# A two-hop graph layer on one core: products of ones ahead of the first step, and a new order of loads, sums and products

**Profile.** How to read it: one execution, slowest core, us unless ns; L and a number is a source line. 1 busy time by engine, 2 the same in 40 slices (tenths; PEclk the granted TensorE clock), 3 DMA queues, 4 the chain that set the end, 5 groups by cost and what they waited for, 6 DMA issues and landing times.

```text
span 175.2 us, 2027 instructions
## 1 busy us (share of the span) xinstructions
PE 161.5 (92%) x736; PEld 138.3 (79%) x736; DVE 84.9 (48%) x153; ACT 80.8 (46%) x156; POOL 30.2 (17%) x55
## 2 busy tenths in 40 slices
PE   0059999999999999999999999999999999999993
PEld 0048888888888888886788888888888889999992
DVE  0567678888876976955054041226312225400121
ACT  2778789999977994904235222122221222200000
POOL 1237945653055710000000000000000000000000
PEclk9999999999999999999999999999999999999999
DMA  5999999988996000000013930002300000500112
GB/s 178 402 417 414 401 412 406 372 320 295 351 308 156 4 0 0 0 0 0 4 35 80 424 129 0 2 4 82 137 0 0 0 4 18 201 0 0 53 49 98
DMA packets 8023, 25.20 MB, mean 144 GB/s; under 512 B 867, under 2 KB 2659, under 8 KB 8013
## 3 DMA queue, kind: packets, MB, share of 16 engines
q1 hardware_dynamic: 7581, 24.38, 37.8%
q10 hardware_dynamic: 432, 0.69, 1.2%
HBM read 22.14 MB, written 2.77 MB: 142 GB/s over the span
## 4 chain that ended last, share of the span: by engine, by line
PE 92%; DMA 3%; DVE 2%; POOL 1%; issue 1%; ACT 0%; SPq 0%; POOLq 0%; DVEq 0%
PE bank L541 47%; PE bank L577 45%; DMA AT<-in_adj_t_dram 3%; DVE S L390 1%; ACT g L323 0%; POOL power L249 0%; DVE y_out L491 0%; POOL S L240 0%; SPq L194 0%; DVE g_scale L424 0%; DVE base L399 0%; DVE part_sums L395 0%; DVEq L389 0%; POOLq L248 0%; POOLq L232 0%
## 5 line engine op out<-in xcount | busy, mean ns | idle before, releaser
L541 PE MATMUL bank<-g,ring 128*128 128x512 f32 (+1 forms) x352 | 82.9, 398 | 10.7 <-ACT g L323 10.7
L541 PEld LDWEIGHTS bank<-g,ring 128*128 128x128 f32 (+1 forms) x352 | 66.1, 188 | 27.1 <-issue 10.7
L577 PE MATMUL bank<-ring,z 128*128 128x468 f32 (+1 forms) x384 | 78.8, 367 | 0.0
L577 PEld LDWEIGHTS bank<-ring,z 128*128 128x128 f32 x384 | 72.2, 188 | 6.5
L335 ACT CAST ring<-AT 128x468 fp32r<-128x468 f32 (+1 forms) x33 | 18.2, 569 | 43.6 <-PE bank L577 43.6
L473 DVE TENSOR_TENSOR ring<-AT,ring 128x468 fp32r<-128x468 f32 (+1 forms) x30 | 18.2, 625 | 34.2 <-ACT ring L335 28.0
L408 DVE SCALAR_TENSOR_TENSOR S<-S,AT 128x1354 f32<-128x1354 f32 (+1 forms) x11 | 17.2, 1561 | 0.8 <-POOL S L240 0.8
L429 DVE TENSOR_TENSOR ring<-S,ring 128x1024 fp32r<-128x1024 f32 x10 | 12.3, 1226 | 6.8 <-ACT ring L312 6.8
L491 DVE TENSOR_TENSOR y_out<-bank,x_res 128x468 f32<-128x468 f32 (+1 forms) x12 | 7.0, 622 | 16.9 <-PE bank L577 16.9
L340 ACT ACTIVATE z<-bank,d_scale 128x512 fp32r<-128x512 f32 (+1 forms) x12 | 7.4, 691 | 14.1 <-PE bank L541 14.1
L312 ACT CAST ring<-S 128x1024 fp32r<-128x1024 f32 x11 | 11.4, 1035 | 1.0 <-DVE S L390 0.6
(11 more groups left out here) (42 smaller groups left out, 36.0 us busy)
## 6 DMA issues: line engine op xcount, KB each, us to landing
AT<-in_adj_t_dram SPq DMA_DIRECT2D x10, 677.0 KB, 6.6
S<-in_adj_dram SPq DMA_DIRECT2D x10, 677.0 KB, 8.5
x_in<-in_x_dram SPq DMA_DIRECT2D x11, 256.0 KB, 5.6
x_res<-in_x_t_dram SPq DMA_DIRECT2D x1, 2708.0 KB, 9.3
out_dram<-y_out SPq DMA_DIRECT2D x8, 234.0 KB, 2.2
out_dram<-y_out SPq DMA_DIRECT2D x4, 209.0 KB, 1.9
S<-in_adj_dram ACTq DMA_DIRECT2D x2, 256.0 KB, 4.4
AT<-in_adj_t_dram SPq DMA_DIRECT2D x2, 256.0 KB, 4.9
```

Source lines behind the costliest of these rows:

```text
L541: return nc.tensor.matmul(dst, stationary, rhs[0:r, parts[1], :], start=first, stop=final)
L577: last = nc.tensor.matmul(out_bank(span, j), z[0:r, k, parts[0], j * P:(j + 1) * P], both[0:r, parts[1], 0:w], start=k == 0 and parts == ( ...
```

**Timings so far.**

| | us |
|---|---|
| median of 3 runs | 177.32 |
| runs | 176.56, 177.32, 177.72 |
| profiled execution | 177.11 |
| its span, first to last instruction | 175.2 |
| TensorE busy in it | 161.5 |
| VectorE, ScalarE, GpSimd busy | 84.9, 80.8, 30.2 |

**Computes.**

```
def reference(x, adj):                  # x 1354 x 512, adj 1354 x 1354, float32
    h = relu(layernorm(x))              # over the 512 columns, eps 1e-5
    S = (adj + adj.T) * 0.5 + eye
    d = where(S.sum(1) > 0, S.sum(1) ** -0.5, 0)
    B = d[:, None] * S * d[None, :]
    return x + (adj @ B) @ h
```

**Patch.**

1. VectorE first fills a part of `g` that is written much later, 128x512, with ones; TensorE then makes 20 products of it with itself into the last bank, whose first real product starts afresh.
2. GpSimd makes the tail masks first. Then for each block it makes the powers and after them the diagonal of the next block. The diagonal of block 0 is added by VectorE.
3. For each block A is loaded ahead of A.T, and A.T has semaphores of its own: the diagonal waits for A alone, the sum for A.T and the diagonal. SP waits for x of block 0 before it goes on to block 1. Block 0 is cut at 512 and 1152, and its last piece of A.T goes last on ScalarE's queue.
4. VectorE's sum of a block is two instructions: columns up to 1024 into S, the others straight into `S_hi`, each with its own row sum; the degree adds the two. ScalarE's upper copies go, but for block 0's, which comes after the centring of block 1.
5. VectorE makes the scale ahead of the rest of S. In ScalarE's list, g of block X comes before the centring of Y.
6. From step 6 on, a step goes bank by bank, three products for each, and waits for all of its operands at its start.

```
+    WARM = 20
+    BY_KIND = 6
-    FIRST_CUTS = ((0, 512), (512, LOC), (LOC, N))
+    FIRST_CUTS = ((0, 512), (512, LOC + P), (LOC + P, N))
...
             fetch_x(0)
-            for j, (c0, c1) in enumerate(FIRST_CUTS):
+            for j, (c0, c1) in enumerate(FIRST_CUTS[:-1]):
                 sp.dma_start(AT[:, 0, c0:c1], AT_in[0:P, c0:c1]).then_inc(load_first[j], 16)
+            sp.wait_ge(load_x[0], 16)
             for b in range(1, NB + 1):
                 r = rows_of(b)
                 fetch_x(b)
-                sp.dma_start(AT[0:r, b, :], AT_in[b * P:b * P + r, :]).then_inc(load_row[b - 1], 16)
                 if b >= AROWS:
                     sp.wait_ge(rests, b - AROWS + 1)
-                    sp.wait_ge(hi_copied, b - AROWS + 1)
+                    sp.wait_ge(first_hi_copied, 1)
                 sp.dma_start(S[0:r, b % AROWS, :], A[b * P:b * P + r, :]).then_inc(load_row[b - 1], 16)
+                sp.dma_start(AT[0:r, b, :], AT_in[b * P:b * P + r, :]).then_inc(load_turned_row[b - 1], 16)
...
-                if b == 0:
-                    pool.wait_ge(eye_ready, 1)
-                    pool.wait_ge(load_first[0], 32)
-                else:
-                    pool.wait_ge(load_row[b - 1], 32)
+                pool.wait_ge(load_row[b - 1], 16)
...
-            add_diagonal(0)
-            powers(0)
-            add_diagonal(1)
-            powers(1)
-            add_diagonal(2)
             tail_masks()
-            for b in range(2, NB + 1):
-                if b + 1 <= NB:
+            pool.wait_ge(eye_ready, 1)
+            for b in range(NB + 1):
+                powers(b)
+                if b < NB:
                     add_diagonal(b + 1)
-                powers(b)
...
-                act.wait_ge(row_summed, k + 3 if k > 0 else 2)
+                act.wait_ge(row_summed, 2 * k + 2)
...
+            c0, c1 = FIRST_CUTS[-1]
+            act.dma_start(AT[:, 0, c0:c1], AT_in[0:P, c0:c1]).then_inc(load_first[-1], 16)
             x_moments(0)
             x_centre(0)
             head_row(0)
             scale_g(0)
-            copy_hi(0)
             x_moments(1)
             x_centre(1)
+            copy_first_hi()
             for n in range(1, FULL):
                 head_row(n)
-                copy_hi(n)
                 x_moments(n + 1)
                 scale_g(n)
                 x_centre(n + 1)
             head_row(X)
-            copy_hi(X)
             x_moments(Y)
+            scale_g(X)
             x_centre(Y)
-            scale_g(X)
-            copy_hi(Y)
             scale_g(Y)
...
                     if j == 0:
-                        dve.wait_ge(diag_added, 1)
+                        dve.wait_ge(eye_ready, 1)
+                        nc.vector.tensor_tensor(S[:, 0, 0:P], S[:, 0, 0:P], eye2[:, :], ALU.add
+                                                ).then_inc(first_diag_added, 1)
+                        dve.wait_ge(first_diag_added, 1)
...
-                dve.wait_ge(load_row[b - 1], 32)
-                dve.wait_ge(diag_added, b + 1)
-                nc.vector.scalar_tensor_tensor(out=S[0:r, b % AROWS, :], in0=S[0:r, b % AROWS, :], scalar=1.0,
-                                               in1=AT[0:r, b, :], op0=ALU.mult, op1=ALU.add,
-                                               accum_out=row_sum[0:r, b:b + 1]).then_inc(row_summed, 1)
-                dve.wait_ge(row_summed, b + 3)
+                dve.wait_ge(load_turned_row[b - 1], 16)
+                dve.wait_ge(diag_added, b)
+                nc.vector.scalar_tensor_tensor(out=S[0:r, b % AROWS, 0:LOC], in0=S[0:r, b % AROWS, 0:LOC], scalar=1.0,
+                                               in1=AT[0:r, b, 0:LOC], op0=ALU.mult, op1=ALU.add,
+                                               accum_out=row_sum[0:r, b, 0:1]).then_inc(row_summed, 1)
+                nc.vector.scalar_tensor_tensor(out=S_hi[0:r, b, :], in0=S[0:r, b % AROWS, LOC:N], scalar=1.0,
+                                               in1=AT[0:r, b, LOC:N], op0=ALU.mult, op1=ALU.add,
+                                               accum_out=row_sum[0:r, b, 1:2]).then_inc(row_summed, 1)
...
+            nc.vector.memset(g[:, FULL, 0, :].bitcast(f32), 1.0).then_inc(warm_ready, 1)
             add_first_rows()
...
                     rest_g(n - 1)
+                scales(n)
                 rest_row(n)
-                scales(n)
...
-                for parts in ((0, 0), (1, 0), (0, 1)):
-                    if parts == (1, 0):
+                if k < BY_KIND:
+                    order = [(i, parts) for parts in ((0, 0), (1, 0), (0, 1)) for i in range(LO)]
+                else:
+                    order = [(i, parts) for i in range(LO) for parts in ((0, 0), (0, 1), (1, 0))]
+                    pe.wait_ge(rests, k + 1)
+                    pe.wait_ge(g_ready, k + 1)
...
+            pe.wait_ge(warm_ready, 1)
+            for _ in range(WARM):
+                nc.tensor.matmul(bank[LO - 1][:, :], g[:, FULL, 0, 0:P], g[:, FULL, 0, :], start=True, stop=True)
             for k in range(FULL):
                 step(k)
```

More of the change, by code:

```diff
@@ L100, in graph_layer @@
         positive = sb("positive", [P, NB + 1], f32)
-        row_sum = sb("row_sum", [P, NB + 1], f32)
+        row_sum = sb("row_sum", [P, NB + 1, 2], f32)
         base = sb("base", [P, NB + 1, 2], f32)
@@ L110, in graph_layer @@
         load_row = [sem(f"load_row{b}") for b in range(1, NB + 1)]
+        load_turned_row = [sem(f"load_turned_row{b}") for b in range(1, NB + 1)]
         load_x = [sem(f"load_x{b}") for b in range(NB + 1)]
@@ L114, in graph_layer @@
         out_done = sem("out_done")
+        warm_ready = sem("warm_ready")
         zeroed = sem("zeroed")
@@ L120, in graph_layer @@
         masks_ready = sem("masks_ready")
+        first_diag_added = sem("first_diag_added")
         diag_added = sem("diag_added")
@@ L136, in graph_layer @@
         g_ready = sem("g_ready")
-        hi_copied = sem("hi_copied")
+        first_hi_copied = sem("first_hi_copied")
         heads = sem("heads")
@@ L310, in head_row, with copy_first_hi @@
                 wait_slot(act, k)
-                act.wait_ge(row_summed, k + 3 if k > 0 else 2)
+                act.wait_ge(row_summed, 2 * k + 2)
                 nc.scalar.copy(ring[:, k % SLOTS, 0, 0:LOC], S[:, k % AROWS, 0:LOC]).then_inc(heads, 1)
[L314 to L317, removed]
+            def copy_first_hi():
+                act.wait_ge(row_summed, 3)
+                nc.scalar.copy(S_hi[:, 0, :], S[:, 0, LOC:N]).then_inc(first_hi_copied, 1)
             def scale_g(b):
@@ L358, in _ @@
             head_row(X)
-            copy_hi(X)
             x_moments(Y)
+            scale_g(X)
             x_centre(Y)
-            scale_g(X)
-            copy_hi(Y)
             scale_g(Y)
-            act.wait_ge(hi_copied, NB + 1)
+            act.wait_ge(row_summed, 2 * NB + 3)
             head_column(C_SECOND)
@@ L405, in add_rows @@
                 r = rows_of(b)
-                dve.wait_ge(load_row[b - 1], 32)
-                dve.wait_ge(diag_added, b + 1)
-                nc.vector.scalar_tensor_tensor(out=S[0:r, b % AROWS, :], in0=S[0:r, b % AROWS, :], scalar=1.0,
-                                               in1=AT[0:r, b, :], op0=ALU.mult, op1=ALU.add,
-                                               accum_out=row_sum[0:r, b:b + 1]).then_inc(row_summed, 1)
-                dve.wait_ge(row_summed, b + 3)
+                dve.wait_ge(load_turned_row[b - 1], 16)
[6 more added lines that the diff above has]
+                                               accum_out=row_sum[0:r, b, 1:2]).then_inc(row_summed, 1)
             def degree(b):
                 r = rows_of(b)
[L415 to L418, removed]
+                dve.wait_ge(row_summed, 2 * b + 3)
+                nc.vector.tensor_scalar(base[0:r, b, 1:2], row_sum[0:r, b, 0:1], row_sum[0:r, b, 1:2], TINY,
+                                        ALU.add, ALU.max).then_inc(degree_ready, 1)
+                nc.vector.tensor_scalar(positive[0:r, b:b + 1], row_sum[0:r, b, 0:1], row_sum[0:r, b, 1:2], 0.0,
+                                        ALU.add, ALU.is_gt).then_inc(positive_ready, 1)
             def scales(b):
@@ L515, in _ @@
             nc.vector.tensor_tensor(d_scale[:, :], power[:, 0:NB, 1], positive[:, 0:NB], ALU.mult).then_inc(d_ready, 1)
-            dve.wait_ge(hi_copied, NB + 1)
+            dve.wait_ge(first_hi_copied, 1)
             rest_column(C_SECOND)
@@ L545, in step @@
                 pe.wait_ge(g_head, k + 1)
-                for parts in ((0, 0), (1, 0), (0, 1)):
-                    if parts == (1, 0):
+                if k < BY_KIND:
[4 more added lines that the diff above has]
+                    pe.wait_ge(g_ready, k + 1)
+                for i, parts in order:
+                    if k < BY_KIND and i == 0 and parts == (1, 0):
                         pe.wait_ge(rests, k + 1)
-                    if parts == (0, 1):
```

(5 more changed lines are left out.)

**Outcome.** Change in run time: -0.92%.

The changed kernel takes 175.36 us, the median of 15 runs (175.01 to 177.01), against 177.06 for the kernel before beside it; the ratio is 0.9908, with a 95% interval of 0.9883 to 0.9932. The forecast was 175.1. Of the runs, ten lie at 175.01 to 175.49 with a mean granted clock of 1.00 (0.998 in one), five at 176.51 to 177.01 with 0.99.

The account below looks back on a forecast made before the run. TensorE was taken to bound the kernel from its first product at 10.73 us. The products of ones gave -2.0 and all other terms 0: 177.11 - 2.0 + 0 = 175.1 us, own range 174.6 to 175.6, overall 174.4 to 176.6.

Parts of the forecast that it names:

- Products of ones: Before the first real product, 20 products in TensorE's idle time raise the clock, removing the slow start: -2.0 us.
- The start: Row block 0: earlier diagonal and later pieces of A.T nearly cancel; 0, between -0.3 and +0.45 us.
- the second rival: Block 0's last piece lands late on ScalarE's queue, first product at 12.0 or so: 176.3 us; chance 10%.
- Feeding step 1: Block 1's g is ready at 15.9, 0.35 us before step 1 wants it: 0.
- Later steps: VectorE's round for a block takes 4.5 to 5.4 us, within TensorE's 5.5; step order by bank costs nothing: 0.
- the third rival: Each block's VectorE round waits for GpSimd's slower power, 6.0 us against TensorE's 5.5: 179.6 us; chance 5%.
- The end: Tail step, wanted at 65.9: its last block's sum begins over a microsecond earlier, spare 1.5 us: 0.
- The first rival: Clock falls back in the gap before the real products, or never rises: 177.1 us, 176.2 if half; together 14%.
- The chances: Odds for the whole time against a 1% line: faster (under 175.55 us) 0.64, same 0.32, slower (over 179.1) 0.04.

Follow-up runs that it names:

- all_three: Changed kernel with Y's centring before g of X, six later products of ones, block 0's old cuts and queue, no SP wait for x: 174.91 us, ratio 0.9861.
- centre_first: Changed kernel with ScalarE's centring of block Y ahead of g of block X again: 175.15 us, ratio 0.9887.
- rest_first: Changed kernel with VectorE's rest of S ahead of the scale again: 176.16 us, ratio 0.993.
- only_ones: Kernel before the change with the 20 products of ones alone: 176.66 us, ratio 0.9965.
- few_ones: Changed kernel with 12 products of ones instead of 20: 177.68 us, ratio 1.0013.
- old_cuts: Changed kernel with block 0 cut at 512 and 1024, last A.T piece on SP's queue, no SP wait for x: 174.89 us, ratio 0.989.
- more_ones: Changed kernel with 26 products of ones instead of 20: 175.3 us, ratio 0.9911.
- only_ones_held: Kernel before the change with 20 products of ones and six more that wait for block 0's lower sum: 176.86 us, ratio 0.997.

**Why the prediction was right, and where it was off.**

**Products of ones, -2.0.** Right, in mechanism and size. Step 0 took 1.99 us less; without the ones the gain is gone, and the ones alone keep 0.6 of it, so the other half of the mechanism, that the feeding must follow, is shown too. They ended at 8.4 where 8.0 was worked out, and the gap was 2.4 where 2.7 was.

**The start, 0 between -0.3 and +0.45.** It was +0.12. Both ends are real: with the diagonal on VectorE and the old cuts the first product comes at 10.44 and 10.45, against 10.60 to 10.85 in the three traces with the diagonal on GpSimd and the same cuts, so the diagonal gave some 0.3, and the new cuts with their queue and wait took 0.4. That they cancelled was worked out. The second piece landed at about 7.2 where 7.3 was worked out. That the third would be late, the second rival, didn't happen.

**Feeding step 1, 0.** The stall that the ones alone would uncover, 0.8, measured 0.9, and the scale behind the rest alone 0.6 to 0.7. Of the 0.35 that block 1's g was to have to spare nothing was left: it was ready at 16.28, 0.17 before step 1 began, and behind the g of block 0 TensorE had taken 0.14 to begin (10.72 to 10.86); the step lost 0.07. What ate the margin: the sum of block 1 was to start 0.4 earlier, but VectorE waited for its A.T up to 12.45, where both loads were there at 11.66 before, and the head cast came 0.07 earlier than before instead of 0.5. This is no accident of one execution. In seven of the nine traces with the new cuts, queue and wait VectorE waits 0.18 to 1.21 us for that load, in neither of the two without them. In `all_three` it looks like this:

```profile
11.43 1.23 DVE L405 SCALAR_TENSOR_TENSOR S<-S,AT 128x1024 f32<-128x1024 f32 x1
...
14.83 0.71 ACT L320 ACTIVATE g<-xr,g_scale 128x512 fp32r<-128x512 f32 x1
```

There g is ready at 15.54, step 1 begins at 16.03 and loses nothing. So block 0's new cuts, its last piece's queue or SP's new wait, of which the prediction said that it costs nothing, took the margin; the runs undo the three only together.

**Later steps, 0.** Right: 5.49 us each from step 2 to step 8. GpSimd's power grew, as the third rival had it, but less. The line view of the changed kernel, and one of its rounds:

```profile
L251 POOL TENSOR_TENSOR power<-base,neg_half x12: 699/1189/1192, 8.9 to 62.5; 128x2 f32<-128x2 f32 x11, 96x2 f32<-96x2 f32 x1
```
```profile
55.63 0.74 DVE L446 SCALAR_TENSOR_TENSOR g<-xr,g_scale,g 128x512 fp32r<-128x512 f32 x1
...
55.74 1.19 POOL L251 TENSOR_TENSOR power<-base,neg_half 128x2 f32<-128x2 f32 x1 [0.78 <-DVE base L417]
```

Its median rose from 0.70 to 1.19: nine of the twelve begin, like this one, 0.1 us after a rest of g and take 1.19, and the three that take 0.70 to 0.71 have VectorE idle beside them. This agrees with the rule of the Trainium skill ("GPSIMD Engine Reference", section "1. Specifications") on the shared interfaces. A round of VectorE's is 4.65 us in the trace, between the 4.5 and the 5.4 that were given, and under the 5.7 from which the rival would have decided.

**The end, 0 with 1.5 to spare.** This step failed: the tail step lost 0.30. The working followed VectorE and the load and was right there, but didn't follow what stands behind the instruction that was moved on ScalarE: g of X, put ahead of Y's centring, waits for a scale that VectorE makes only after Y's sum. `centre_first` shows it.

**The first rival, 14%.** It was under-priced: the clock fell in 5 of 15 runs. It cost about 1.5 us there and not 2.0; in the traces that show a fall after a gap of 3.0 us or less only some eight products go at half the pace and the first ones don't (the changed kernel's own trace shows none). The forecast stood since it holds for two runs in three, and a median takes the side of the more. There is luck in that: in `rest_first` and `only_ones` half the runs fell, and beyond half the median would have gone with them, to about 176.6. The Trainium skill ("TensorE: Matmul & The Clock Gate", section "Why this matters for your kernels") had warned of gaps; the trace of `few_ones` agrees, with 0.50 after 4 us without products.

**The chances.** Most was put on over 1%; the ratio of 0.9908 is on the other side of that line by a tenth of a per cent, and its interval, 0.9883 to 0.9932, lies on both sides. Without the 0.30 of the tail it would by the sum be 0.989, over the line.

**What to carry to other kernels.**

Work in an engine's idle time before its first real instruction is worth what it makes faster, but the gain goes through only if the next stages can keep up: work out for the new date when each operand is wanted, for the first steps and for the last. Where an instruction is moved ahead on an in-order engine, ask what it waits for and what now stands behind it. A gap that is left after warming up is a chance, not a state: look at the spread of the runs, not at one trace. A second burst, released by an event near the gap's end, is the remedy that did best here, though on one chip only.

**What the runs showed of the hardware.**

The granted clock can fall after a gap is over: in the traces of `old_cuts`, `rest_first` and `only_ones`, behind gaps of 2.7 to 3.0 us, three or four real products ran at the full pace before some eight at half. In that of `few_ones`, with a gap of 4.2 us, it fell in the gap. Which run is hit can be read from its mean granted clock: in the changed kernel, `more_ones` and `old_cuts` each run at 0.99 is over a microsecond longer than each at 0.998 or more. With `only_ones` it isn't: its runs at 0.99 lie at 176.59 to 177.09 and those at 1.00 at 176.55 to 176.82, since without the fall TensorE stalls 1.5 us at steps 1 and 2 for its operands, as `only_ones_held` shows. There a fall of the clock cost 0.1 us in the median, as the next operands were late anyway, and it hid the very stalls that were looked for.

A stall costs a little more than its gap: with the clock up, the second product behind each gap followed the first by 0.31 us instead of 0.23 (`only_ones_held`, steps 0, 1 and 2).
